# fc1 with two matmuls for each block of the contraction, and the scales' mantissas applied to the sums in PSUM

### What does this kernel compute?

```python
attn_in = jnp.tanh(jnp.einsum('bsd,da->bsa', x, W1) + b1)
scores = jnp.einsum('bsa,a->bs', attn_in, v)
p = softmax(where(mask, scores[:, None, :], NEG_INF))   # mask by prompt type: l <= j, l >= j or l != j
c = jnp.einsum('bjl,bld->bjd', p, x) / cnt[..., None]

h = layernorm(c) * ln_gamma + ln_beta
w1 = (fc1_q - 128).reshape(4, 128, 2048) * fc1_scales[:, None, :]     # (512, 2048)
w2 = (fc2_q - 128).reshape(16, 128, 512) * fc2_scales[:, None, :]     # (2048, 512)
z = silu(h @ w1 + fc1_bias) @ w2 + fc2_bias
out = x + (c + 0.5 * z)
```

### What does the change do?

fc1's weights become one fp32r tile `w1`: (code - 128) times the power of two in the scale. A code needs few bits, so this tile is exact and has no low part, and a block of the contraction is two matmuls: `w1` with `hT_hi` and with `hT_lo`. The mantissas of the scales are applied along the way: after block c, ScalarE multiplies the partial sum in PSUM by the mantissa of block c divided by that of block c + 1 (`rescale`, one pass over 128x512 for c = 0, 1, 2); SILU's scale brings in the last mantissa. Two hidden tiles, k and k + 1, take turns. The ffn of an element is now 32 slots; in each TensorE does block c of two tiles (4 matmuls), the conditioning's steps of that slot, and two row blocks of fc2 (6 matmuls). The conditioning plans are rewritten for the slots, and some of their steps run for element b + 2. h has its own tile `h_rows`, so in the queue the loads of x's columns now stand ahead of the transfers of h. The scales of fc1 are loaded in turn to two small buffers, and `w1_lo` is gone.

```diff
+        s1_col = vec_cols[:, 2 * ND + NF + 2:NROWS]
+        def cond_steps(b, i, steps, turn, moved):
+
+            first = isinstance(b, int) and b == 0
+            out = []
+            if not (isinstance(b, int) and b == B - 1):
+                out += [(1, name, n) for name, n in steps.get(i - DELAY if first else i, []) if first or i >= 0]
+                out += [(1, name, n) for name, n in (turn if first else moved).get(i, [])]
+            if not (isinstance(b, int) and b >= B - 2):
+                out += [(2, name, n) for name, n in steps.get(i - SLOTS, [])]
+            return out
+
+        def fc1_slot(i):
+
+            g, c = divmod(i + 5, ND)
+            return g // NH, 2 * (g % NH), c
...
+        ACT_PLAN = {-4: [("XT", 0)], -3: [("XT", 1)], -1: [("XT", 2)], 0: [("XT", 3)], 1: [("TANH", 0)], 2: [("SC", 0)],
+                    7: [("EXPE", 0), ("EXP", 0)], 8: [("EXP", 1)], 9: [("EXP", 2)], 10: [("U", 0)], 13: [("PZ", 0)],
+                    14: [("PZ", 1)], 15: [("PZ", 2)], 16: [("PZ", 3)]}
+        DVE_PLAN = {-4: [("TURN", 0), ("TURN", 1)], -3: [("XT", 0), ("TURN", 2)], -2: [("XT", 1), ("TURN", 3)],
+                    -1: [("XT", 2)], 0: [("XT", 3)], 1: [("PAR", 0)], 3: [("SCAN", 0)], 4: [("COLS", 0)],
+                    5: [("ROWMAX", 0)], 6: [("ARGS", 0)], 7: [("XS", 0)], 10: [("PC", 0), ("USUM", 0)],
+                    11: [("U", 0), ("XS", 1)], 12: [("DSUM", 0)], 14: [("LN", 0), ("XS", 2)],
+                    15: [("LN", 1), ("XS", 3)], 16: [("LN", 2)], 17: [("LN", 3)], 18: [("RSTD", 0)], 19: [("H", 0)]}
...
+        ACT_MOVED = {25: [("AFFINE", 0), ("AFFINE", 1)], 26: [("AFFINE", 2), ("AFFINE", 3)]}
+        DVE_MOVED = {24: [("TURNH", 0), ("TURNH", 1), ("TURNH", 2), ("TURNH", 3)], 26: [("SPLITH", 0), ("SPLITH", 1)],
+                     27: [("SPLITH", 2)], 28: [("SPLITH", 3)]}
...
             def turn(b, p):
 
+                sp.wait_ge(xs_used, (b + 1) * NJ)
+                load_columns(b + 1)
                 if not by_pe(b):
                     move_h(b)
-                sp.wait_ge(xs_used, (b + 1) * NJ)
-                load_columns(b + 1)
...
+                nc.scalar.activation(y_f[k % 2][:], y_ps[k % 2][:], ACT.Silu, bias=b1[:, k:k + 1],
+                                     scale=mant[:, (ND - 1) * NF + k:(ND - 1) * NF + k + 1]).then_inc(silu_done, 1)
+
+            def rescale(b, k, c):
+
+                act.wait_ge(part_done, part_count(b, k, c))
+                nc.scalar.activation(y_ps[k % 2][:], y_ps[k % 2][:], ACT.Copy, scale=ratio[:, c * NF + k:c * NF + k + 1]).then_inc(scaled, 1)
...
             def w1_values(k0):
-                q, sc, _, _ = w1_views(k0)
-                dve.wait_ge(w1_in[k0 // ND], 32)
-                v.scalar_tensor_tensor(sc, q, -128.0, sc, ALU.add, ALU.mult).then_inc(w1_unit[k0], 1)
+                q, e, w = w1_views(k0)
+                bits = e.bitcast(I32)
+                dve.wait_ge(w1_in[k0 // NG], 32)
+                v.tensor_scalar(bits, bits, 23, 23, ALU.logical_shift_right, ALU.logical_shift_left).then_inc(w1_unit[k0], 1)
+                dve.wait_ge(w1_unit[k0], 1)
+                v.scalar_tensor_tensor(w, q, -128.0, e, ALU.add, ALU.mult).then_inc(w1_unit[k0], 1)
...
+            def fc1(b, k, c):
+
+                if c == 0:
+                    if k >= 2 or not is_first(b):
+                        pe.wait_ge(silu_done, b * NF + (k - 1))
+                    if is_first(b) and k in w1_unit:
+                        pe.wait_ge(w1_unit[k], 2)
+                else:
+                    pe.wait_ge(scaled, part_count(b, k, c - 1))
+                if k == 0:
+                    pe.wait_ge(hT_done, b * ND + (c + 1))
+                o, w = y_ps[k % 2][:], w1[:, c, k * P:(k + 1) * P]
+                mm(o, w, hT_hi[:, c, :], start=(c == 0), stop=False, skip_group_check=True)
+                last = mm(o, w, hT_lo[:, c, :], start=False, stop=True, skip_group_check=True)
+                last.then_inc(part_done if c < ND - 1 else fc1_done, 1)
...
+            def ffn(b, p):
+                for i in range(SLOTS):
+                    ahead, k, c = fc1_slot(i)
+                    if not (ahead and is_last(b)):
+                        fc1(b + ahead, k, c)
+                        fc1(b + ahead, k + 1, c)
+                    for ahead, name, n in cond_steps(b, i, PE_PLAN, PE_TURN, {}):
+                        steps[name](b + ahead, n, p if ahead == 2 else 1 - p)
+                    for r in (2 * (i % 2), 2 * (i % 2) + 1):
+                        fc2(b, i // 2, r)
```

More of the change, by code:

```diff
@@ L26, in build @@
     UNITS2 = ((0, 1), (1, 2), (2, 4), (4, 6), (6, 8), (8, 10), (10, 12), (12, 16))
-    NROWS = 2 * ND + NF + 2
+    NROWS = 2 * ND + NF + 2 + ND * NF
+    NG = NF // ND
+    NH = NF // 2
+    SLOTS = 2 * NF
+    PARTS = 2 * (ND - 1) * NH
     assert tuple(cond_w.shape) == (D, P)
@@ L44, in build @@
         with ExitStack() as raw:
-            q1, s1, q2, s2 = (raw.enter_context(nc.sbuf_tensor(name, shape, dt)) for name, shape, dt in (
-                ("fc1_codes", [P, ND, F], I32), ("fc1_scaled", [P, ND, F], F32),
+            q1, q2, s2 = (raw.enter_context(nc.sbuf_tensor(name, shape, dt)) for name, shape, dt in (
+                ("fc1_codes", [P, ND, F], I32),
                 ("fc2_codes", [P, NF, D], I32), ("fc2_scaled", [P, NF, D], F32)))
-        w1_hi = sb("w1_hi", [P, ND, F], F32R)
-        w1_lo = sb("w1_lo", [P, ND, F], F32R)
+        w1 = sb("w1", [P, ND, F], F32R)
         w2_hi = sb("w2_hi", [P, NF, D], F32R)
         w2_lo = sb("w2_lo", [P, NF, D], F32R)
+        e1 = [sb(f"e1_{i}", [P, ND, NG * P]) for i in range(2)]
+        h_rows = sb("h_rows", [P, ND, S])
         wc_hi = sb("wc_hi", [P, ND, P], F32R)
@@ L212, in build @@
         hT_done = sem("hT_done")
+        part_done = sem("part_done")
+        scaled = sem("scaled")
+        ratio_ready = sem("ratio_ready")
         fc1_done = sem("fc1_done")
@@ L228, in build @@
[L228 to L233, removed]
+        z_rows = sem("z_rows")
@@ L297, in w1_views @@
             cols = slice(k0 * P, dict(UNITS1)[k0] * P)
-            return tuple(t[:, :, cols] for t in (q1, s1, w1_hi, w1_lo))
+            g = k0 // NG
+            part = slice((k0 - g * NG) * P, (dict(UNITS1)[k0] - g * NG) * P)
+            return q1[:, :, cols], e1[g % 2][:, :, part], w1[:, :, cols]
         def w2_views(k0):
@@ L354, in _ @@
             for g in range(2, ND):
+                for k0 in w1_unit:
+                    if k0 // NG == g - 2:
+                        sp.wait_ge(w1_unit[k0], 2)
                 load_w1(g)
@@ L513, in exp_e, with exps @@
                                      ACT.Exp).then_inc(exp_done, 1)
-            def exps(a, _):
+            def exps(a, n):
                 act.wait_ge(args_ready, a * 2 + 1)
[L517 to L521, removed]
+                for J in range(NJ) if is_first(a) else (2 * n, 2 * n + 1):
+                    if J < NJ:
+                        blk = p_f[:, J * P:(J + 1) * P]
+                        nc.scalar.activation(blk, blk, ACT.Exp, bias=s_col[:, J:J + 1]).then_inc(exp_done, 1)
+                if is_first(a) or n == 2:
+                    act.wait_ge(args_ready, a * 2 + 2)
+                    nc.scalar.activation(c_f, c_f, ACT.Exp, bias=m_col[:, 0:1]).then_inc(exp_done, 1)
             def first_usum(a, _):
@@ L577, in w2_hi_part, with ffn @@
                 nc.scalar.activation(hi, wf, ACT.Copy, scale=0.5).then_inc(w2_unit[k0], 1)
[L579 to L593, removed]
-                            weights[name](k0)
[L595 to L602, removed]
+            weights = {"W2": w2_hi_part}
+            def ffn(b):
+                for i in range(SLOTS):
+                    ahead, k, c = fc1_slot(i)
+                    if not (ahead and is_last(b)):
+                        for t in (k, k + 1):
+                            if c < ND - 1:
+                                rescale(b + ahead, t, c)
+                            else:
+                                silu(b + ahead, t)
+                    if is_first(b) and i % 4 == 0:
+                        y_hi_part(i // 2 + 1)
+                    if is_first(b) and i % 4 == 3 and i < SLOTS - 1:
+                        y_hi_part((i + 1) // 2)
+                    for ahead, name, n in cond_steps(b, i, ACT_PLAN, ACT_TURN, ACT_MOVED):
+                        steps[name](b + ahead, n)
+                    if is_first(b):
+                        for name, k0 in ACT_LATE.get(i, []):
+                            weights[name](k0)
             for name, n in ACT_FIRST:
@@ L608, in _ @@
                     steps[name](0, n)
-            for c in range(ND):
+            for c in range(3):
                 h_scaled(0, c)
-            ffn(0, True, True)
-            ffn(1, True)
+            act.wait_ge(ratio_ready, 1)
+            for t in (0, 1):
+                rescale(0, t, 0)
+            h_scaled(0, 3)
+            for c in (1, 2):
+                for t in (0, 1):
```

(206 more changed lines are left out.)

81 lines of the change are left out of this document (24 added, 57 removed), and 7 rows, old and new, of tables (DVE_LATE, DVE_STEADY).

### What does the profiler show before the change?

One profiled execution on the slowest core, in us unless ns is written; L12 is line 12 of the kernel. 1 busy time (PEld: TensorE's weight loads), 2 busy tenths in 40 slices (PEclk: granted clock), 3 DMA queues, 4 the chain that ended last, 5 costly groups with the idle time before them and its releaser, 6 DMA issues.

```text
span 1587.1 us, 20994 instructions
## 1 busy us (share of the span) xinstructions
PE 1571.5 (99%) x7259; PEld 1270.1 (80%) x7259; DVE 950.5 (60%) x1918; ACT 432.0 (27%) x662; POOL 177.9 (11%) x156
## 2 busy tenths in 40 slices
PE   8999999999999999999999999999999999999999
PEld 5778788787887878788787887878878787887887
DVE  7887556655665565646666566556655656466522
ACT  3553322222231232312322222222322223123111
POOL 4102011110101101011110111101011010111100
PEclk9999999999999999999999999999999999999999
DMA  9803022040310404013040220403104040130200
GB/s 283 234 1 80 1 47 61 2 105 1 54 55 14 93 1 89 19 26 81 1 107 1 41 66 1 107 1 54 53 12 96 1 84 24 24 83 0 54 1 27
DMA packets 271311, 82.75 MB, mean 52 GB/s; under 512 B 247498, under 2 KB 248036, under 8 KB 270692
## 3 DMA queue, kind: packets, MB, share of 16 engines
q1 hardware_dynamic: 271152, 81.31, 21.7%
q10 hardware_dynamic: 52, 0.01, 0.0%
HBM read 49.83 MB, written 16.78 MB: 42 GB/s over the span
## 4 chain that ended last, share of the span: by engine, by line
PE 95%; DVE 3%; ACT 1%; issue 1%; DMA 0%; SPq 0%; DVEq 0%; ACTq 0%
PE y_ps L1045 14%; PE z_ps L1079 14%; PE z_ps L1080 14%; PE z_ps L1081 14%; PE y_ps L1046 14%; PE y_ps L1047 14%; PE a_ps L1009 1%; PE a_ps L1014 1%; PE a_ps L1010 1%; PE a_ps L1011 1%; PE a_ps L960 1%; PE a_ps L962 1%; PE a_ps L961 1%; PE a_ps L966 1%; PE a_ps L977 1%
## 5 line engine op out<-in xcount | busy, mean ns | idle before, releaser
L561 ACT ACTIVATE y_f<-y_ps,vec_cols 128x512 f32<-128x512 f32 x256 | 176.6, 690 | 912.7 <-PE y_ps L1047 901.8
L1045 PE MATMUL y_ps<-hT_hi,w_hi 128*128 128x512 f32 x1016 | 406.4, 400 | 0.3
L1079 PE MATMUL z_ps<-w_hi,y_hi 128*128 128x512 f32 x1024 | 398.7, 389 | 0.1
L1081 PE MATMUL z_ps<-w_hi,y_lo 128*128 128x512 f32 x1024 | 398.4, 389 | 0.0
L1080 PE MATMUL z_ps<-w_lo,y_hi 128*128 128x512 f32 x1024 | 398.4, 389 | 0.0
L1046 PE MATMUL y_ps<-hT_lo,w_hi 128*128 128x512 f32 x1016 | 396.7, 390 | 0.0
L1047 PE MATMUL y_ps<-hT_hi,w_lo 128*128 128x512 f32 x1016 | 396.6, 390 | 0.0
L849 DVE CAST y_hi<-y_f 128x512 fp32r<-128x512 f32 x240 | 109.6, 457 | 248.8 <-PE z_ps L1081 204.0
L1045 PEld LDWEIGHTS y_ps<-hT_hi,w_hi 128*128 128x128 f32 x1016 | 191.1, 188 | 60.2 <-issue 21.1
L1046 PEld LDWEIGHTS y_ps<-hT_lo,w_hi 128*128 128x128 f32 x1016 | 191.0, 188 | 42.1 <-issue 3.6
L1079 PEld LDWEIGHTS z_ps<-w_hi,y_hi 128*128 128x128 f32 x1024 | 192.2, 188 | 40.4 <-DVE w_lo L840 0.5
(11 more groups left out here) (208 smaller groups left out, 1199.8 us busy)
## 6 DMA issues: line engine op xcount, KB each, us to landing
x<-in_x_dram SPq DMA_DIRECT2D x64, 256.0 KB, 3.4
out_dram<-x SPq DMA_DIRECT2D x64, 256.0 KB, 2.2
x_cols<-in_x_dram SPq DMA_DIRECT2D x240, 64.0 KB, 2.2
h_cols<-scratch SPq DMA_DIRECT2D x224, 64.0 KB, 2.1
fc_codes<-in_L_ffn_fc_q_dram SPq DMA_DIRECT2D x8, 1024.0 KB, 15.2
fc_scaled<-in_L_ffn_fc_scales_dram SPq DMA_DIRECT2D x8, 1024.0 KB, 17.0
scratch<-in_L_cond_W_dram SPq DMA_DIRECT2D x1, 256.0 KB, 4.7
b2h<-in_L_ffn_fc_bias_dram SPq DMA_DIRECT2D x1, 256.0 KB, 15.4
```

The costliest lines, as they stand in the source:

```text
L561: nc.scalar.activation(y_f[k % 2][:], y_ps[k % 2][:], ACT.Silu, bias=b1[:, k:k + 1]).then_inc(silu_done, 1)
L1045: mm(o, w1_hi[:, c, cols], hT_hi[:, c, :], start=(c == 0), stop=False)
L1079: mm(z_ps[r][:], y_hi[k % 2][:, rows], w2_hi[:, k, :], start=(k == 0), stop=False)
L1081: last = mm(z_ps[r][:], y_lo[k % 2][:, rows], w2_hi[:, k, :], start=False, stop=(k == NF - 1))
```

### What were the times without the change?

| what | value |
| --- | --- |
| time, median of 3 runs | 1589.35 us (1588.07 to 1591.4) |
| time of the profiled execution | 1588.93 us |
| its span in the profile | 1587.1 us |
| TensorE matmul busy | 1571.5 us (99%), 7259 instructions |
| VectorE busy | 950.5 us (60%) |
| ScalarE busy | 432.0 us (27%) |
| GpSimd busy | 177.9 us (11%) |
| mean granted TensorE clock | 0.999 |

### Did it help?

Run time went down by 11.1%.

The changed kernel takes 1413.46 us (median of 4 runs, 1413.05 to 1415.24), the kernel before 1589.69 us in the same comparison. The ratio is 0.8893, with a 95% interval of 0.8878 to 0.8909: 176 us less. The profiled execution took 1413.05 us, its span is 1411.4 us.

A forecast was written before the change was run, and what follows sets the result against it. TensorE was taken to bound the kernel: 1589 - 232 = 1357 us dense, plus 49 us in the steady loop and 8 us at the start, less a few, gave 1408 us, range 1370 to 1440.

The forecast's parts named there:

- The dense sum: Whole kernel with TensorE working without gaps: 1589 us less 232 us for the removed fc1 matmuls, 1357 us.
- The steady loss: Steady loop: TensorE loses some 3.5 us in each of 14 elements, 49 us in all.
- Exp table load and scans: Steady element: Exp table load and Exp passes in slot 7 lose about 1 us, VectorE in scan slots 0.7 us.
- The turn of h: Steady element: column loads ahead of h's transfers make h land near slot 26.3, costing TensorE about 2 us.
- The start: First element and first pair of hidden tiles: about 8 us lost.
- a ScalarE that is nearly full: First element: ScalarE also splits y and fc2's weights and is nearly full, within the about 8 us lost.
- The way to the other side: Every slot bound by TensorE, two ScalarE passes and conditioning's passes, 3.2 us a slot, 1700 us total; slower had chance 0.02.

### Why was the prediction right, and where it was not?

**Main cause.** The kernel went from 1589.7 to 1413.5 us, 176 us less, because fc1 went from three matmuls of 128x512 to two for each block of the contraction, 1024 fewer in all, and TensorE's time for them is nearly the time of the kernel. Putting a third matmul back into the changed kernel brings it from 1413.5 to 1607.5 us, 194 us; taking it out of the old kernel brings that from 1589.7 to 1434.5 us, 155 us. Neither the 768 rescale passes of ScalarE nor the new plans make the kernel faster at equal TensorE work: with three matmuls the new schedule is 18 us slower. With two it is 21 us faster, where the old plans leave TensorE waiting for VectorE's splits (31.5 us over 28 waits).

**The dense sum held as a floor.** The prediction took TensorE to work without a gap but for named stalls: 1024 matmuls less at 0.2265 us each are 232 us, giving 1357 us. In dense stretches of the changed kernel matmuls do start 0.22 to 0.23 us apart (884.06, 884.29, 884.51 us), but no run reached the sum; the nearest, with ScalarE's rescale passes left out, took 1389.3 us. The remaining 56 us are what the prediction put at 49 us for the steady loop and 8 us for the start, less a few. The total of 1408 us came within 6 us of 1413.46 by luck: one part was put at twice its size and the other at a quarter.

**The steady loss was mis-sized.** It was put at 3.5 us for each element, 49 us. It is 1.9 us an element (83.96 us against 82.04 dense), and 24.5 us from the attention-score matmul of element 3 to the end. Step by step:

- Exp table load and scans, 1.7 us an element: no wait of TensorE in the steady loop belongs to them. ScalarE waited for TensorE 42.0 + 11.2 = 53 of 171 us ahead of its rescale and SILU passes, so it had room for the load.
- The turn of h, 2 us an element: it was to come late because the column loads stand ahead of its transfers in the queue. That step failed; the loads were nearly over when h was ready. In the timeline of the changed kernel:

```profile
884.17 8.30 SPq L342 DMA_DIRECT2D x_cols<-in_x_dram  x16
892.59 10.69 SPq L384 DMA_DIRECT2D h_cols<-scratch  x16
...
890.23 1.91 DVE L841 TENSOR_SCALAR scratch<-scratch,mv,columns 128x512 f32<-128x512 f32 x4
...
904.76 2.49 DVE L848 STREAM_TRANSPOSE h_rows<-h_cols 128x512 f32<-128x512 f32 x4 [2.05 <-DMA h_cols<-scratch]
```

  h was ready at 890.23 + 1.91 = 892.14 us and its first transfer left at 892.59: the column loads in front of it took 0.45 us at most. The transpose began at 904.76 us, in the middle of slot 25 (fc1 of slot 26 begins at 905.82 us), not at slot 26.3. ScalarE's scaling of h then ran ahead of a SILU, and TensorE waited up to 0.9 us for that SILU, 5.2 us in thirteen waits from 257 us on. That the scaling of h makes these waits is read from the timeline; no run moved it.
- A wait that was not forecast: at five of the seams between two elements the projection of x waits for a low part that VectorE has queued behind a split which itself waits for fc2, 7.1 us. With the low part put ahead of the split the wait fell to 1.6 us and the kernel took 1407.3 us.
- The rest, 24.5 - 7.1 - 5.2 = 12 us, lies mostly in gaps of about 0.1 us where TensorE takes up work after a semaphore. With the rescale passes and their waits left out, this stretch is 6.1 us shorter, and the gaps of 0.1 us behind the first matmul of an fc1 block fell from 6.6 to 1.0 us in all. The other half was not traced to one cause.

**The start was under-sized.** "About 8 us" for the first pair of hidden tiles and the first element was 31.8 us: 4.8 before the first fc1 matmul and 27.0 behind it.

- The rescale passes cost 16 us of the 27: without them the stretch from the first fc1 matmul to the attention-score matmul of element 3 took 196.2 instead of 212.4 us. The prediction had put the loss down to a ScalarE that is nearly full. That step failed: ScalarE was busy for 24.9 of the first 33.6 us and for 60.6 of the next 94.8. In those first 33.6 us the passes cost 8.7 us, 2.6 as waits of TensorE and 6.1 because the same matmuls ran at a mean granted clock of 0.80 instead of 1.00. Whether the waits alone bring the low clock isn't shown: with a third matmul put back, TensorE was idle for 4.5 us in this stretch and its clock stayed at 1.00.
- VectorE, which the prediction did not count there, makes fc1's weights in two passes, those of fc2, the conditioning and the splits of y, and has more work in slots 7 to 10 than they last. TensorE waits 7.1 us for the weights of tile 8. With those made three slots earlier a wait of 4.1 us for SILU took their place, behind a pass of ScalarE that itself waited 6.57 us for VectorE, and the stretch gained only 3.2 us. Part of this is in the 16 us too, since without the rescale passes the wait for these weights was 5.9 us.
- A loss of this size doesn't need the new schedule: with one of the three fc1 matmuls of each block left out of the old kernel, which has no rescale passes, about 20 us were lost in the same stretch.
- Before the first fc1 matmul, the normalisation of h begins 2.9 us later on VectorE (39.12 against 36.25 us), and TensorE, granted 0.50 of its clock from 35 to 40 us, was still in its filling matmuls when h was there. Moving VectorE's scaling of fc1's tile 2 behind the splits of h gave no clear gain (1411.5 us), and the first fc1 matmul came anywhere from 41.87 to 45.28 us in five kernels with the same start. So a part of the 4.8 us is chance.

**The way to the other side** was a slot bound by the round trip from TensorE to ScalarE and back, 3.2 us a slot and 1700 us in all. In the trace of the changed kernel a slot without conditioning lasts about 2.3 us (fc1 matmuls at 885.42 and 887.69 us), with ScalarE waiting for TensorE (330.8 us in all at the rescale passes). With two tiles in turn, the matmuls of fc2 and of the other tile cover it.

### What carries over to other kernels?

Where one engine is busy without a gap, the number of its instructions times their pace gives the gain, but it is an upper bound: taking the same matmul out was worth 155 us in one schedule and 194 in another. A scaling that can wait until the sum is cheap on an engine with room, if two accumulators take turns and other matmuls fill the round trip: with TensorE's work equal, 48 passes in each element and the plans for them cost 0.16 of 96.5 us. Price the first iteration by itself, since an engine that prepares weights there can be behind while the steady loop has room, and look at each wait for how often it comes before multiplying it.

### What did the runs show of the hardware?

- ScalarE may write a PSUM bank in the middle of an accumulation, and matmuls that don't start a group add to what it wrote. The Trainium skill, "PSUM — Partial Sum Buffer", section "The four PSUM rules", says that writes of ScalarE neither set nor clear the bits that choose between adding and overwriting; this kernel rests on it, 768 times.
- Passes of VectorE with two inputs in SBUF took longer beside GpSimd: the scans took 2.04 and 2.13 us at 84 us, where GpSimd was busy from 83.15 to 90.99 us, and 1.23 us at 931.96 us, where it was idle. That agrees with the Trainium skill, "SBUF — State Buffer", section "Who interferes with whom", which has GpSimd share VectorE's second read port.
- TensorE dropped to the lower of its two clocks, 1.2 GHz, in the middle of the first fc1 tiles: the granted clock was 0.50 from 50 to 60 us, and matmuls of 128x512 started 0.43 us apart (59.18, 59.61 us) instead of 0.23. Idle time alone doesn't tell when: from 40 to 60 us TensorE was idle for 3.9 us at a mean clock of 0.67, and in the run with a third fc1 matmul put back it was idle for 4.9 us at 1.00.
